# Products that nobody reads, in the stages that turn node rows into columns

## The edit

`keep_busy` issues products of a 128x128 piece of the identity, read as bf16, with 496 bf16 columns of a constant tile; they go to a PSUM bank of their own, which nothing reads, and wait for nothing. `norm_stats` gets 24 of them at its start in five layers (edge, both expert layers with gates, the turning-only layer, the last). `edge_in`, `gate_rows` and `nodes_turned` with products get 12 at the start of TensorE's program, ahead of the wait for the weights. In each tile one more is issued: behind the product in `edge_in` and `gate_rows`, behind the turn in `nodes_turned`.

```diff
+NORM_FILLS, IN_FILLS = 24, 12
...
+def keep_busy(pe, g, bank, count):
+    for _ in range(count):
+        pe.matmul(bank[:, 0:2 * WINDOW], g.ident[:].bitcast(BF16)[:, 0:128], g.of_head[:].bitcast(BF16), start=True, stop=True)
...
-def norm_stats(nc, g, name, values=None):
+def norm_stats(nc, g, name, values=None, fills=0):
...
+        fill_out = st.ps("fill_out", [128, 512]) if fills else None
         with st.block() as block:
+            if fills:
+                @block.tensor
+                def _(pe):
+                    keep_busy(pe, g, fill_out, fills)
...
 def edge_gat(nc, g, A):
-    norm_stats(nc, g, "edge_norm")
+    norm_stats(nc, g, "edge_norm", fills=NORM_FILLS)
...
+        fill_out = st.ps("fill_out", [128, 512])
...
             @block.tensor
             def _(pe):
+                keep_busy(pe, g, fill_out, IN_FILLS)
                 pe.wait_ge(w_in, 16 * 6)
...
                     pe.matmul(ep[j % 2][:, 0:2 * H], one_row[:], const[:], start=False, stop=True).then_inc(e_done, 1)
+                    keep_busy(pe, g, fill_out, 1)
...
                     for k in range(KD):
                         mm = pe.transpose(tp[j % 2][:, k * P:(k + 1) * P], tile[:, j, k * 128:(k + 1) * 128], g.ident[0:P, 0:P])
                     mm.then_inc(turned, 1)
+                    keep_busy(pe, g, fill_out, 1)
...
                 if heads is not None:
                     pe.sem_inc(done, GRP)
+                    keep_busy(pe, g, fill_out, IN_FILLS)
                     pe.wait_ge(w_in, 32)
                     in_turns(pe, (turn, 0), (multiply, 1))
...
                     mm.then_inc(done, 1)
+                    keep_busy(pe, g, fill_out, 1)
...
                 pe.sem_inc(done, GRP)
+                keep_busy(pe, g, fill_out, IN_FILLS)
                 pe.wait_ge(w_in, 16 * (1 + len(bias)))
...
-    norm_stats(nc, g, f"{name}_norm")
+    norm_stats(nc, g, f"{name}_norm", fills=NORM_FILLS)
...
-    norm_stats(nc, g, "all_norm")
+    norm_stats(nc, g, "all_norm", fills=NORM_FILLS)
...
-    norm_stats(nc, g, "top_norm")
+    norm_stats(nc, g, "top_norm", fills=NORM_FILLS)
```

## The program it belongs to

```python
# L0 ffn: one expert of 32 for each row
logits = xf @ router_w.T + router_b
idx = jnp.argmax(logits, axis=-1)
...
# L1 gnn: edge scores; s is linear in the node rows of both ends
msg = (node_feats[src] + edge_feats) @ W1.T + b1
s = msg @ W4.T + b4 + (node_feats @ W5.T + b5)[dst]
...
# L1 ffn: the same two experts for all rows; the rows are only turned here
h = jax.nn.gelu(jnp.einsum('nd,edf->enf', xf, W1) + b1[:, None, :], approximate=False)
...
# L2 ffn: two experts of 8 for each row
gate_logits = x_flat @ Wg + bg + bias
topk_vals, topk_idx = jax.lax.top_k(gate_logits, TOP_K)
...
# L3 ffn: one weight for each row; the upper half of the rows is processed
weights = (jnp.einsum('bsd,do->bso', x, wr) + br)[..., 0]
```

## The kernel as it stood

| what | value |
|---|---|
| median of three runs | 5361.3 us (5359.38 to 5363.87) |
| the profiled execution, its own time | 5358.89 us |
| its span | 5357.1 us |
| mean granted TensorE clock over the span | 0.835 |
| PE busy over the span | 3536.3 us (66%) |

### Profiler output for the unedited kernel

The page is one execution under the profiler, slowest core; times in us unless marked ns, Lnnn a source line. Parts: engine busy times, 40 slices in busy tenths (PEclk is TensorE's granted clock), DMA queues, the critical chain, the costliest instruction groups (busy, mean ns, idle before and its releaser), DMA issues. The chain is left out here.

```text
span 5357.1 us, 65064 instructions
## 1 busy us (share of the span) xinstructions
PE 3536.3 (66%) x17025; PEld 2564.0 (48%) x17039; DVE 2953.5 (55%) x6866; ACT 918.5 (17%) x2005; POOL 1660.0 (31%) x1548
## 2 busy tenths in 40 slices
PE   0583785364922776956679898989719636557359
PEld 0352553233511553733357686767518624345247
DVE  4696765324948977568841213030422258687657
ACT  0200001121000011204721213131304310000022
POOL 3376660224765850020010000000040246657200
PEclk9897897585965997979889898989759868879769
DMA  4276894243765970002366362626122226756200
GB/s 125 77 191 193 279 352 139 83 111 116 190 195 180 377 261 16 2 4 92 163 213 199 101 205 79 202 85 203 55 75 69 65 58 178 205 155 184 71 34 19
DMA packets 471878, 749.97 MB, mean 140 GB/s; under 512 B 70098, under 2 KB 343790, under 8 KB 467161
## 3 DMA queue, kind: packets, MB, share of 16 engines
q1 hardware_dynamic: 317021, 502.62, 28.4%
q0 software_dynamic: 82176, 177.60, 12.8%
q10 hardware_dynamic: 72436, 66.76, 3.7%
HBM read 593.67 MB, written 152.81 MB: 139 GB/s over the span
## 5 line engine op out<-in xcount | busy, mean ns | idle before, releaser
L883 PE MATMUL gin_up_sums<-gin_ring,gin_high 125*128 125x504 f32 (+1 forms) x1400 | 533.2, 381 | 32.6 <-PEq L184 32.6
L883 PE MATMUL gin_up_sums<-gin_ring,gin_low 125*128 125x504 f32 (+1 forms) x1400 | 524.4, 375 | 0.0
L863 DVE BATCH_NORM_STATS2 gin_up_stat<-gin_mlp_z 128x6 f32<-128x500 f32 (+1 forms) x112 | 70.1, 626 | 586.1 <-ACT gin_mlp_z L937 586.1
L2522 POOL IOTA two_seats_pid<- 125x1 f32 x1 | 0.1, 132 | 1145.7 <-ACTq L2519 1145.7
L883 PEld LDWEIGHTS gin_up_sums<-gin_ring,gin_high 125*128 125x128 f32 x1400 | 268.3, 192 | 74.3 <-issue 37.3
L883 PEld LDWEIGHTS gin_up_sums<-gin_ring,gin_low 125*128 125x128 f32 x1400 | 268.5, 192 | 40.5 <-issue 3.7
L3505 PE MATMUL adj_counts_part<-adj_counts_far,adj_counts_low 128*128 128x325 bf16 x1032 | 217.6, 342 | 103.3 <-DVE adj_counts_far L3481 43.3
L3134 PE MATMUL edge_sum_part<-edge_ring_rows,edge_sum_hot 128*125 x832 | 214.5, 407 | 64.2 <-DVE edge_sum_hot L1916 64.0
L3206 POOL DMA_INDIRECT edge_edge_held<-edge_table,src_e x204 | 212.6, 1042 | 105.9 <-issue 58.2
L3134 PE MATMUL loops_sum_part<-loops_ring_rows,loops_sum_hot 128*125 x832 | 212.0, 414 | 48.4 <-DVE loops_ring_rows L1495 44.6
L3134 PE MATMUL gat_sum_part<-gat_ring_rows,gat_sum_hot 128*125 x832 | 204.7, 400 | 18.8 <-issue 10.3
(11 more groups left out here) (863 smaller groups left out, 8102.1 us busy)
## 6 DMA issues: line engine op xcount, KB each, us to landing
gin_ring<-gin_adj SPq DMA_DIRECT2D x80, 1260.0 KB, 5.8
gin_ring<-gin_adj SPq DMA_DIRECT2D x60, 945.0 KB, 4.8
edge_own_rows<-edge_attr_quads_in SPq DMA_DIRECT2D x97, 512.0 KB, 12.3
gin_adj<-adj_counts_tile SPq DMA_DIRECT2D x25, 1575.0 KB
gat_sum_ef<-edge_attr_t_in SPq DMA_DIRECT2D x128, 256.0 KB
pre<-edge_edge_held ACTq DMA_DIRECT2D x204, 128.0 KB
edge_ring_rows<-pre SPq DMA_DIRECT2D x51, 512.0 KB
pre<-gat_gat_held ACTq DMA_DIRECT2D x144, 128.0 KB
```

What stands on the lines that cost most here:

```text
L863: v.bn_stats(stat[:, f, p * 6:(p + 1) * 6], z1[:, f, t0 * P:(t0 + n) * P]).then_inc(stats, 1)
L883: mm = pe.matmul(sums[h][k][:, 0:n * PC].rearrange("p (t n) -> p t n", n=PC), piece[:, t, k * 128:(k + 1) * 128], counts, start=(t == 0 an ...
L2522: pool.iota(pid[:], pattern=[[0, 1]], base=0, channel_multiplier=1, allow_small_or_imprecise_dtypes=True).then_inc(made, 1)
```

## Forecast, written ahead of the run

TensorE at half clock was taken to bound the four stages with products. Edge 11 us, gates and last 5 to 6 each, turning-only 0 to 2, summed as 26 to 29 us saved, gave 5337 us, range 5322 to 5395.

## On the chip

The kernel needs nearly the same time, 0.17% less.

The changed kernel takes 5350.3 us (median of 15 runs, 5346.6 to 5359.7) against 5361.0 us of the kernel before (15 runs, 5354.2 to 5365.5), 10.7 us less: ratio 0.9983, 95% interval 0.9976 to 0.9991. The five stages do not share it evenly.

| stage | before | after | difference |
|---|---|---|---|
| first gate | 31.2 us | 22.7 us | -8.5 |
| edge | 45.7 us | 53.0 us | +7.3 |
| turning only | 18.3 us | 16.6 us | -1.7 |
| second gate | 31.2 us | 22.7 us | -8.5 |
| last | 32.2 us | 33.4 us | +1.2 |

What follows compares the result with a forecast made beforehand.

Steps and rivals of the forecast that it cites:

- all five stages ran at half clock: The five stages turning node rows into columns, four with products and one that only turns, run at clock 0.50.
- TensorE set the pace of those with products: In the four stages with products TensorE has work nearly all the time: 31.3 of 32 us, 29.0 of 29 us.
- only the fillers inside the tiles lie on the path: Of 293 added products only the 5x25 inside tiles lie on the path; the others run on an otherwise idle TensorE.
- I take the clock as mostly held: All five stages: the raised clock mostly stays up, giving 5337 us; chances 0.52 faster, 0.14 same, 0.34 slower.
- the predicted 11 us of gain: Edge stage: 0.72 us saved and 0.25 added a tile, from 1.81 to about 1.35 us, 11 us in all.
- the predicted 5 to 6 us: Each gate and the last stage: 0.48 us saved and 0.25 added a tile, 5 to 6 us per stage.
- The way to the other side: Clock falls back after the first few tiles, 125 fillers cost 0.4 us each on the path: about 5400 us; slower 0.34.
- 0.43 us a filler predicted: A product of about 500 columns, some 0.22 us at full clock, costs about 0.43 us at the low one.
- the sum: Gains of the edge stage, two gates, last stage and turning-only stage, put at 26 to 29 us together.
- the 0.48 predicted: Gate tile: four small float32 products, each falling from 0.24 us to 0.12 at the raised clock, save 0.48 us.
- the 0 to 2 us of the turning-only stage: The stage that only turns was to give a gain of 0 to 2 us.
- GpSimd's 1.26 us: Edge stage: GpSimd takes 1.26 us a tile, just below the forecast tile of about 1.35 us.

## Afterwards

### Why the prediction had the direction right and the size wrong

The main cause of the measured 10.7 us is TensorE's clock in the two gate stages: the fillers raise it from 0.50 to 1.00 (1.2 to 2.4 GHz) and hold it there, and each gate falls from 31.2 to 22.7 us, counted from its first turn to its last product. With the fillers taken out of the gates' tiles alone the gates took 29.7 and 28.9 us and the kernel 5364.5 us, so nothing was left of the gain. The turning-only stage adds 1.7 us. Of these 18.7 us, 8.5 are given away again, 7.3 in the edge stage and 1.2 in the last one, where the clock is not held.

- That all five stages ran at half clock, that TensorE set the pace of those with products, and that only the fillers inside the tiles lie on the path: right. In the first gate before, TensorE was busy 31.27 of 32 us at 0.50. With the edge and the last stage freed of fillers in their tiles, but not of those ahead, the edge loop took its old 45.7 us, at half clock still. One part of those ahead was not free: the twelve ahead of the last stage ran at half clock up to its first turn, which came 15.9 us after the row statistics began instead of 14.3. In that same run without fillers in these tiles, the twelve ran at full clock, and the first turn came after 14.3 us as before.
- "I take the clock as mostly held": this step failed. It asked one question for five stages, with one answer. The edge stage lost the clock just as its first tiles were turned, after TensorE had waited 1.24 us for the projection and the first tile, and ran all 25 tiles at 0.50, at 2.13 us each instead of mostly 1.79 before; the predicted 11 us of gain became 7.3 us of loss. The last stage held it for about ten tiles only, and the predicted 5 to 6 us became a loss of 1.2.
- The way to the other side (the clock falls back, and the fillers are paid in full) was the right mechanism. It came true in the edge stage, and in the last one behind its tenth tile. Its price was nearly right: 0.43 us a filler predicted; in the edge loop the first filler of a tile added 0.34 us (2.13 less 1.79), and where a second was put in, it added 0.41 (2.54 less 2.13).
- The size of the clock's worth, where it is held: too small for the gates (5 to 6 us each predicted, 8.5 measured), since the sum halved only the products. The turns halve too: a gate tile went from 0.45 us of turns and 0.70 of products to 0.22, 0.36 and 0.21 of filler. So the products gave 0.34 us a tile, less than the 0.48 predicted, and the turns, which the sum left out, gave 0.23. The filler cost 0.21 us where 0.25 was put down, and the 0 to 2 us of the turning-only stage were right (1.7). The terms of the predicted sum add up to 26 to 31 us, not 26 to 29.
- What the edge stage lacked was told apart by three runs. Eight more fillers ahead of its loop let it begin at 1.00, but it was back at 0.50 after about five tiles: 48.3 us. Two fillers in each tile, without those eight, left it at 0.50 from the start: 62.7 us. Both together held 1.00: 34.9 us instead of 53.0, at 1.40 us a tile, and the kernel took 5338.0 us. The last stage likewise stayed up with two in each tile (27.9 us instead of 33.4).
- The edge stage's limit was misread too. The prediction let a tile come down to 1.35 us, with GpSimd's 1.26 us just below it. But 1.26 us is how long one indirect DMA kept GpSimd in the row it read, not how far apart two of them are: with both edits in place they followed each other 1.49 us apart, against TensorE's 1.40 us a tile. The loop became 10.8 us shorter than in the kernel before (45.7 to 34.9), but from the first turn to the first step that works on what GpSimd sent the stage took 50.2 us instead of 58.5, only 8.3 less. That the loop's 10.8 us look like the predicted 11 is luck: they are those of a tile with two fillers. With one, at full clock, a tile took 1.19 us and not 1.35.
- Open: whether the last stage falls because of the pause at the border of its group of five, or would have fallen without it. In all four runs with one filler a tile there, the clock fell in the pause behind the tenth tile or within 1.2 us of its end. No run took that pause away alone; with two fillers in each tile the loop stayed up across it.
- Open too: what the 24 fillers in the row statistics give. No run left them out alone. In the edge stage of the changed kernel the clock stood at 1.00 while VectorE took the statistics (1203 to 1209), was back at 0.50 from 1210 to 1212, and came up again under the twelve ahead of the loop.

The Trainium skill's "PE-mode transpose" (Part 4 of "TensorE: Matmul & The Clock Gate") says that a turn by the transpose mode doesn't count as TensorE work for the clock in the way that a product does. The trace agrees as far as it goes: the stage that only turns ran at 0.50 before, with TensorE busy 13.96 of 20 us, and with a product beside each pair of turns it came up to 1.00 in its seventh tile. That the turns' mode is the cause is not shown: the gates, which had products beside their turns, ran at 0.50 before as well, with TensorE busy 31.27 of 32 us.

### What to carry to other kernels

A product that nobody reads is a bet on the clock, and the bet is settled stage by stage: at full clock it cost 0.21 us a gate tile here and gave back 0.57 (turns and products from 1.15 to 0.58 us), at half clock it cost 0.34 in an edge tile and gave nothing. So two things are to be read for each loop separately, the granted clock in the stretch just ahead of its first tile and the one some tiles later, before the gain of one stage is multiplied by the number of stages. A loop that starts low may come up by itself, as the turning-only one did, or not: in the edge loop a second filler alone only made it longer (62.7 us against 53.0), closing the pause ahead of it alone held the clock for five tiles, and it took both. And where TensorE gets faster, read how far apart the records of the engine behind it start, not only how long one of them is (1.49 and 1.19 us on GpSimd here).

### What the runs showed of the hardware that was not expected

- The clock fell with TensorE busy without a pause: with eight more fillers ahead of the edge loop, it went from 1.00 to 0.68 (a stretch that holds both levels) and 0.50 in stretches where TensorE was busy 2.00 of 2.00 us. The section "What's actually happening" in Part 1 of the Trainium skill's "TensorE: Matmul & The Clock Gate" puts the fall down to idleness. Here the engine ran small products, turns and one filler in each 1.19 us when it lost the clock, and the measurement decides.
- The same work ran at either level for a whole loop. The edge loop with two fillers a tile ran 25 tiles at 0.50 when it began low, and 25 tiles at 1.00 when it began high (62.7 and 34.9 us).
- The turning-only stage, whose loop began at 0.50 in the changed kernel, came up inside it with one filler a tile, though nothing but turns stood beside the filler (first turn at 2098.3, stretches of the changed kernel):

```profile
2098.00:2100.00 2.00, 1.73 (x7) 1.25 (x8) 1.85 (x7) 0.57 (x2) 0.00 (x0) 0.50 0.00 0
2100.00:2104.00 4.00, 3.85 (x16) 2.44 (x14) 1.97 (x5) 1.72 (x5) 0.00 (x0) 0.52 0.00 0
2104.00:2108.00 4.00, 3.52 (x23) 1.96 (x21) 2.63 (x8) 2.42 (x7) 0.00 (x0) 1.00 0.00 0
```
